# Other issue orders in a one-core audio tower: opening, four norms, drain

## What was changed

Instructions change places within their engine's queue, and none is added or taken away. In the opening, TensorE issues score(1, 5) behind centre(0), ScalarE issues inverse_root(0) ahead of window_exp(1), and VectorE issues scale(0) ahead of window_total(1). Around norm 1, exchanged(1) goes ahead of scores(3), exp(2) goes behind swapped(1), and window sums 8, 9 and 10 and product 10 go one place ahead. Scale(2) goes ahead of row_sum(5). For norms 4 and 5, inverse_root and scale go one step later. In the drain, the gelu table load goes behind evac_c(13), and on TensorE hidden(1) and turn(0) go later, projections, contexts and the last transposes earlier.

```diff
@@ -217,10 +217,10 @@
             return pair, g, i // 4, i % 4
 
 
-        PRODUCTS = {1: [9], 2: [10], 3: [11], 4: [12], 5: [13], 6: [14], 7: [15]}
+        PRODUCTS = {1: [9, 10], 2: [11], 3: [12], 4: [13], 5: [14], 6: [15]}
 
         SUMS_AHEAD = {8: [15]}
-        SUMS = {4: [10, 11], 5: [12], 6: [13], 7: [14]}
+        SUMS = {4: [11], 5: [12], 6: [13], 7: [14]}
         MEAN_AT = {9: 3, 12: 4, 14: 5}
         VAR_AT = {9: 3, 12: 4, 14: 5}
 
@@ -493,8 +493,8 @@
             for n in range(4):
                 copy_weights(n)
             spread(0)
+            inverse_root(0)
             window_exp(1)
-            inverse_root(0)
             swapped(0)
             copy_weights(4)
             copy_weights(5)
@@ -508,9 +508,9 @@
             spread(1)
             inverse_root(1)
             exp(1)
-            exp(2)
             evac_t(0)
             swapped(1)
+            exp(2)
             evac_c(0)
             evac_g(4)
             for i in range(4, NSTEP + 1):
@@ -522,8 +522,8 @@
                     inverse_root(2)
                 if live(i - 1):
                     exp(i - 1)
-                if i == NSTEP:
-                    act.preload_act_table_set("gelu_and_others")
+                if i - 1 in VAR_AT and i > 10:
+                    inverse_root(VAR_AT[i - 1])
                 if i in VAR_AT:
                     spread(VAR_AT[i])
                 if live(i - 3):
@@ -532,8 +532,10 @@
                     swapped(SWAP_AT[i])
                 if live(i + 1):
                     evac_g(i + 1)
-                if i in VAR_AT:
+                if i in VAR_AT and i < 10:
                     inverse_root(VAR_AT[i])
+                if i == NSTEP:
+                    act.preload_act_table_set("gelu_and_others")
 
             act.wait_ge(s_fload, FLOADS)
             gelu(0)
@@ -694,8 +696,8 @@
             window_sum(2)
             window_sum(3)
             window_max(1)
+            scale(0)
             window_total(1)
-            scale(0)
             window_probs(1)
             direct(4)
             direct(5)
@@ -708,20 +710,21 @@
             window_sum(7)
             max_sub(1)
             row_sum(0)
+            window_sum(8)
             scale(1)
             max_sub(2)
             row_sum(1)
             max_sub(3)
-            window_sum(8)
+            window_sum(9)
             row_sum(2)
-            window_sum(9)
+            window_sum(10)
             for i in range(4, NSTEP + 1):
                 if i in MEAN_AT:
                     centred(MEAN_AT[i])
+                if i == 6:
+                    scale(2)
                 if live(i - 1):
                     row_sum(i - 1)
-                if i == 6:
-                    scale(2)
                 for n in SUMS_AHEAD.get(i, []):
                     window_sum(n)
                 if live(i):
@@ -730,11 +733,14 @@
                     window_sum(n)
                 if live(i - 4):
                     residual(i - 4)
-                if i in VAR_AT:
+
+                if i in VAR_AT and i < 10:
                     scale(VAR_AT[i])
+                if i - 1 in VAR_AT and i > 10:
+                    scale(VAR_AT[i - 1])
             evac_t(NSTEP - 2)
+            residual(NSTEP - 3)
             evac_c(NSTEP - 2)
-            residual(NSTEP - 3)
             nc.vector.tensor_tensor(gsel[:, :].rearrange("p (b e) -> p b e", b=2),
                                     ident[:, :].rearrange("p (b c) -> p b c", b=2)[:, :, 0:E],
                                     ident[:, :].rearrange("p (b c) -> p b c", b=2)[:, :, 32:32 + E], ALU.add).then_inc(s_gsel, 1)
@@ -966,10 +972,10 @@
             idle_work(1)
             score(1, 4)
             idle_work(2)
-            score(1, 5)
             pe.wait_ge(s_vset, 14)
             centre(0)
             idle_work(1, 2)
+            score(1, 5)
             pe.wait_ge(s_qkc, 1)
             variance(0)
             idle_work(2, 2)
@@ -997,8 +1003,8 @@
             idle_work(2, 4)
             pe.wait_ge(s_pool, EARLY)
             transpose_p(0)
+            exchanged(1)
             scores(3)
-            exchanged(1)
             context(0)
             flip_x(4)
             make_g(4)
@@ -1085,14 +1091,14 @@
                     project(i - 4)
 
             transpose_p(NSTEP - 2)
+            project(NSTEP - 3)
+            context(NSTEP - 2)
             hidden(1)
-            context(NSTEP - 2)
-            project(NSTEP - 3)
+            transpose_p(NSTEP - 1)
             gates(0)
-            transpose_p(NSTEP - 1)
             project(NSTEP - 2)
+            context(NSTEP - 1)
             turn(0)
-            context(NSTEP - 1)
             pe.wait_ge(s_sub, NSTEP)
             pe.wait_ge(s_wcoarse, HCH)
             pe.wait_ge(s_wfine, HCH)
```

## The program it belongs to

```python
# x: 64 x 64 x 375, padded to 376 = 47 windows of 8
def tok(x, w, b):
    scores = einsum('bwkf,of->bwko', xp, w) + b
    return sum(xp * softmax(scores, axis=2), axis=2)      # 64 x 47 x 64
def attn(x, Q, K, VO):                                    # 8 heads
    scores = einsum('bhtr,bhur->bhtu', x@Q, x@K) / sqrt(64)
    return einsum('bhtd,hde->bte', softmax(scores) @ x, VO)
def ffn(x, W1, b1, Wg, bg, Wd, bd):                       # 64 -> 256, 8 experts, top 1
    H = gelu(x @ W1 + b1)
    probs = softmax(H @ Wg + bg)
    return sum_e where(argmax(probs) == e, probs[e] * (H @ Wd[e] + bd[e]), 0)
h = tok(x)
h = h + attn(layernorm(h))
h = h + ffn(layernorm(h))
```

## Where the time went without the edit

| | |
|---|---|
| measured, median | 181.41 us |
| the profiled execution | 181.29 us, its span 179.5 us |
| TensorE busy | 161.8 us (90%) |
| VectorE busy | 128.4 us (72%) |
| ScalarE busy | 99.4 us (55%) |
| GpSimd busy | 69.9 us (39%) |
| chain that ended last | TensorE 65%, VectorE 9%, ScalarE 8%, DMA 8% |

### Its profile

One profiled execution on the slowest core, in us unless ns is written; L12 is line 12 of the kernel. 1 busy time (PEld: TensorE's weight loads), 2 busy tenths in 40 slices (PEclk: granted clock), 3 DMA queues, 4 the chain that ended last, 5 costly groups with the idle time before them and its releaser, 6 DMA issues.

```text
span 179.5 us, 4730 instructions
## 1 busy us (share of the span) xinstructions
PE 161.8 (90%) x1912; PEld 110.1 (61%) x1912; DVE 128.4 (72%) x240; ACT 99.4 (55%) x175; POOL 69.9 (39%) x70
## 2 busy tenths in 40 slices
PE   7796988959899979999999989799999999999980
PEld 4352233524568658878787868677667777667750
DVE  2426844697898967997686967458657966977993
ACT  2004204664677858888789896766391783762200
POOL 6400704635579945722933333333040421412400
PEclk9999999999999999999999999999999999999997
DMA  1999990084113500000000000000000100100101
GB/s 17 309 350 377 378 166 0 11 234 112 42 50 96 150 19 4 4 4 0 4 4 4 0 5 0 5 4 0 0 20 5 21 13 9 21 12 15 23 15 28
DMA packets 14542, 11.36 MB, mean 63 GB/s; under 512 B 8216, under 2 KB 14520, under 8 KB 14520
## 3 DMA queue, kind: packets, MB, share of 16 engines
q1 hardware_dynamic: 12723, 10.67, 20.6%
q10 hardware_dynamic: 1797, 0.39, 1.1%
HBM read 10.23 MB, written 0.82 MB: 62 GB/s over the span
## 4 chain that ended last, share of the span: by engine, by line
PE 65%; DVE 9%; ACT 8%; DMA 8%; SPq 6%; issue 3%; ACTq 0%; DVEq 0%
PE bank L1040 15%; DMA x_sb<-in_x_dram 8%; PE bank L878 7%; PE bank L905 6%; PE bank L928 6%; PE bank L917 6%; PE bank L891 5%; SPq L271 5%; ACT GXall L441 4%; PE bank L942 3%; PE bank L859 3%; PE bank L852 3%; DVE ysel L779 3%; PE bank L869 3%; DVE x_sb L776 3%
## 5 line engine op out<-in xcount | busy, mean ns | idle before, releaser
L358 POOL TENSOR_TENSOR Ex<-Ex,rrec 128x752 f32<-128x752 f32 x16 | 23.4, 1460 | 32.8 <-DVE rrec L678 32.8
L389 POOL TENSOR_TENSOR h_fine<-x_sb,h_coarse 128x752 fp32r<-128x752 f32 x8 | 14.4, 1801 | 40.5 <-DVE gates_sq L768 21.9
L776 DVE TENSOR_TENSOR x_sb<-bank,gates_sq 128x512 f32<-128x512 f32 x24 | 16.5, 687 | 9.5 <-PE bank L1040 9.4
L1040 PE MATMUL bank<-wd_coarse,h_coarse 128*128 128x512 f32 x48 | 21.9, 455 | 0.0
L676 DVE TENSOR_REDUCE rsum<-Ex 128x16 f32<-128x752 f32 x16 | 14.9, 933 | 9.5 <-ACT Ex L446 9.3
L441 ACT COPY GXall<-bank 128x504 f32<-128x504 f32 x32 | 17.1, 589 | 4.9 <-PE bank L878 4.9
L1040 PE MATMUL bank<-wd_fine,h_coarse 128*128 128x512 f32 x48 | 18.9, 394 | 0.0
L1040 PE MATMUL bank<-wd_coarse,h_fine 128*128 128x512 f32 x48 | 18.9, 394 | 0.0
L779 DVE TENSOR_REDUCE ysel<-x_sb 128x64 f32<-128x512 f32 x24 | 16.5, 686 | 0.8
L905 PE MATMUL bank<-ident,Ex 111*128 111x111 f32 x128 | 15.6, 264 | 1.1 <-ACT C L458 1.1
L666 DVE TENSOR_REDUCE rmax<-bank 128x16 f32<-128x752 f32 x16 | 14.7, 919 | 1.8 <-PE bank L891 1.8
(11 more groups left out here) (107 smaller groups left out, 287.8 us busy)
## 6 DMA issues: line engine op xcount, KB each, us to landing
x_sb<-in_x_dram SPq DMA_DIRECT2D x8, 750.0 KB, 11.9
wb<-wrows SPq DMA_DIRECT2D x16, 188.0 KB, 3.5
out_dram<-osb SPq DMA_DIRECT2D x23, 23.5 KB
wd_sb<-in_L_ffn_Wd_dram SPq DMA_DIRECT2D x2, 256.0 KB
k_sb<-in_L_attn_K_dram ACTq DMA_DIRECT2D x2, 64.0 KB, 4.9
VOg<-in_L_attn_VO_dram ACTq DMA_DIRECT2D x4, 32.0 KB, 6.7
w_sb<-in_L_ffn_W_dram SPq DMA_DIRECT2D x2, 64.0 KB
out_dram<-osb SPq DMA_DIRECT2D x7, 3.2 KB
```

Source lines behind the costliest of these rows:

```text
L358: pool.tensor_tensor(v, v, rrec[k % 2][:, :].unsqueeze(2).to_broadcast([P, 16, NW]), ALU.mult).then_inc(s_pn, 1)
L776: link(dve, nc.vector.tensor_tensor(z[:, j % 2, :, :], psY[j].rearrange("p (c e) -> p c e", e=E), gate[:, 2 * j + b2, :].unsqueeze(1).to_b ...
L1040: last = mm(psY[j], h[t % 2][:, c, t0:t0 + P], w[:, c, :], start=(c == 0 and i == 0), stop=(c == HCH - 1 and i == 2))
```

## A guess before measuring

TensorE was taken to bound the kernel, so only its waits count: 0.6 + 0.7 + 1.2 + 0.4 = 2.9 us, less 0.2 for seams, gives 181.4 - 2.7 = 178.7 us, range 177.9 to 179.9 us.

## On the chip

Faster: a run takes 1.4% less time than it did.

The changed kernel takes 178.87 us (median of 4 runs, 178.76 to 179.09) against 181.33 us for the kernel before in the same comparison (4 runs). The ratio is 0.9855 with a 95% interval of 0.9836 to 0.9874: 2.46 us, or 1.4%, less.

What follows compares the result with a forecast made beforehand.

Steps and rivals of the forecast that it cites:

- Where a gain counts: Whole kernel: TensorE full from 66 to 103 us and through the experts' part, so only shortening its waits elsewhere can count.
- Opening: Start of the kernel: centre(0) ahead of the last score lets norm 0 overlap the end of the load; 0.6 us gained.
- Norm 1: Around exp(2): putting it behind evac_t(0) and swapped(1), and exchanged(1) into the wait ahead of scores(3), gains about 0.7 us.
- Norm 2: VectorE's queue: scale(2) ahead of row_sum(5), which waits for its exp, removes about 1.2 us of TensorE's 1.3 us wait.
- Norm 4: Lies under a full TensorE, so its reordering was said to gain nothing.
- Drain: Drain: moving inverse_root(5) and the gelu table load, with a later evac_c(12) and gelu(0) as costs; net 0.4 us gained.
- inverse_root(5) ahead of the copies of PT: Drain: moving it removes up to 0.6 us of wait for PT, but delays evac_c(12) by about as much.
- The table load behind evac_c(13): Drain: moving the 1.28 us load removes the 1.1 us wait for C, but gelu(0) and hidden(1) come later.
- seams: Between the reordered places: 0.2 us taken off the summed gain for what is lost there.
- The other side: First expert block 2 us later, waits from norms 1 and 2 back in VectorE's queue: 181.9 us; chance of slower 0.02.

## Review

### Why the total was right, and the drain wrong

The main cause of the gain is the order of instructions around two of the norms ahead of attention. In each place an instruction that had to wait stood in front of one that was ready. On VectorE row_sum(5) waited for its exp in front of scale(2), for which TensorE waited 1.29 us; putting scale(2) ahead was worth 1.35 us (180.22 us with this alone undone, 178.87 us with it). At norm 1, scores(3) on TensorE waited 0.69 us for VectorE to take the scores of step 2 out of its bank, in front of exchanged(1), and exp(2) on ScalarE waited 1.72 us in front of the copies of PT, the transposed probabilities, that the next product reads; putting exchanged(1) ahead of scores(3) and exp(2) behind the copies of PT and XQ was worth 0.93 us (179.80 us with both undone). The opening was worth 0.46 us (179.33 us with it undone). The reordered drain cost 0.41 us (178.46 us with it undone).

The Trainium skill, page "Perfetto Trace Analysis", section "Optimization Strategy", says to find the gaps on the engine that limits a stretch and to make what they wait for start sooner. This case's traces agree for norm 2, where TensorE's wait of 1.29 us for the result of scale(2) is gone and 1.35 us were gained.

Point by point:

- **Where a gain counts.** The prediction took TensorE as the limit, full from 66 to 103 us and through the experts' part, so that time saved ahead of these stretches is kept. That held: transposes that came 2.92 us sooner behind norm 2 still came 2.87 us sooner at step 12.
- **Opening, 0.6 us predicted.** The traces show 0.57 us at the first round with the second group's weights, the undone order 0.46 us in the median. The mechanism was right: norm 0 overlaps the end of the x load, its square starting at 24.64 us where it started at 26.48, and this pays although the last score itself starts 0.38 us later (25.16 against 24.78 us).
- **Norm 1, 0.7 us predicted.** 0.99 us in the traces and 0.93 us by the undone order, so the size was 0.2 to 0.3 us too small. The prediction named both moves that made the gain, but saw the loss in exp(2), 0.83 us long, holding up the copies of PT and XQ and with them the next transposes. TensorE showed no wait for those copies. Its wait was the 0.69 us ahead of scores(3), for VectorE to write Ex from the scores of step 2, and exchanged(1) now runs in it, so that the flips start 1.45 us after scores(3) and not 2.44 us after it. The late exp(2) lets the copies keep up with that: swapped(1) starts at 47.37 us, 2.32 us sooner.
- **Norm 2, 1.2 us predicted.** 1.35 us in the traces and by the undone order. TensorE's wait of 1.29 us for scale(2) went as a whole.
- **Norm 4, nothing predicted.** The lead was 2.9 us on both sides of it. That held.
- **Drain, 0.4 us of gain predicted. This step failed**, in sign: it cost 0.41 us. Three of its terms are known.
  - *inverse_root(5) ahead of the copies of PT was said to cause up to 0.6 us of wait, and moving it to cost about as much again, so that nothing was left.* It caused no wait. It ended 0.05 us before the copy began, which the transposes held back just as long, and TensorE waits 0.61 us for these copies with or without it, because the first copy starts 0.7 us behind the transposes' start and the two take 0.85 us. What was left of the move was its cost, evac_c(12) later behind inverse_root(5): 0.25 us in the traces, 0.33 us between the medians (178.54 us with norms 4 and 5 put back).
  - *The table load behind evac_c(13) was said to remove the wait of 1.1 us for C.* It did: the transposes of step 14 went from a lead of 2.61 us to one of 3.58 us. 0.19 us of this was gone by the first expert block; the new order has a wait of 0.3 us for evac_c(14) on the way there. This part was not undone alone; if the parts add up, the rest of the drain's new order gained 0.33 + 0.67 - 0.41 = 0.59 us, an estimate from the medians.
  - *What I didn't follow was the part of VectorE's queue behind that.* evac_c(15) stands there behind choose(0), and choose(0) waits for turn(0), which the change put behind context(15). So the copy of C of step 15 began 2.34 us after context(15) had ended, where it had begun 0.39 us after, the first expert block of about 1.6 us no longer covered it, and project(15) waited 0.79 us. With turn(0) put back ahead of context(15), and nothing else, the kernel took 178.20 us, 0.67 us less.
- **The total.** 2.7 us predicted, 2.46 us measured. It came out close because norms 1 and 2 gave 0.38 us more than their terms, and so made up for half of the 0.8 us by which the drain missed; the 0.2 us put down for seams took some of the rest. That these errors cancelled is luck.
- **The other side**, a first expert block pushed out by 2 us and waits that come back in VectorE's queue, didn't happen: that block came 3.39 us sooner. The loss that there was did lie in VectorE's queue, but behind that block, at project(15).

What stays open: why the first expert block starts 0.20 us later, measured from the transposes of step 13, with turn(0) put back, which takes 0.20 us from the 0.84 us gained behind it; what exp(2) and exchanged(1) are worth one by one; and what the earlier window sums do by themselves. A kernel with both turn(0) and norms 4 and 5 put back and the rest of the change kept was not run; if the two parts add up it would take 178.87 - 0.67 - 0.33 = 177.9 us, an estimate.

### What to carry to other kernels

In queues that issue in order, look on each engine for an instruction whose operand comes late in front of one that is ready and that the limiting engine waits for; exchanging two such neighbours, scale(2) and row_sum(5), gave 1.35 us here with no work removed. Before moving an instruction, follow not only the wait that it stood in but every queue behind its result, up to the next stretch in which the limiting engine is full: putting context(15) ahead of turn(0) looked free on TensorE and cost 0.67 us by way of VectorE. And before taking an instruction as the cause of a wait that follows it, compare its end with the other releaser's: inverse_root(5) ended just as the transposes let the copy go, and taking it away changed nothing.

### What the runs showed of the hardware

The load of the gelu table took 1.28 us on ScalarE, and the first gelu started 0.02 us behind its end (110.29 + 1.28 = 111.57 us, gelu at 111.59). The Trainium skill, page "ScalarE: Activation LUTs", section "What ACT_TABLE_LOAD costs", gives about 1283 ns for the load and about 1380 ns more for a drain with each switch. The load's own time agrees; no second 1.38 us shows here on either side of it (evac_c(13) ended at 110.28 us, the load started at 110.29), and the measurement decides.

A copy of PT started 0.7 us after the start of the eight transposes that it and its twin read, and the two took 0.85 us, whether ScalarE had been idle for 1.07 us before them or had worked until that moment. The 0.61 us that TensorE waits there is thus set by the transposes and the copies themselves.
